# Products of the whole array issued as four column quarters, with a new order of the kernel's work

## The diff under test

The products kv, q (in their f16 form), gates, skip and rec are each issued as four matmuls of 32 output partitions in place of one of 128, over the same moving data. `probs` holds seven steps in place of five; to make room, `th`, `alpha` and `tc_sb` become views of `wqkv_t`, and `hst` a view of `ut`. In the second attention, chunk 0 is split: groups 0 and 1 come after chunk 1, groups 2 and 3 at the very end. The durations and the clock rule of the model are changed, and with them `PICKS` is a new sequence, and the banks differ.

```diff
 VW = 32
 NBANK = 8
 OWN_SLOTS = 4
-NB = 5
+NB = 7
 RELU_BUFS = 6
 WARM_UP = 4
 SCALE = 1.0 / HD ** 0.5
...
 
 
 UNITS = [(0, c, g) for c in range(NCH) for g in range(NG)] \
-    + [(1, c, g) for c in (1, 2, 0, 3) for g in range(NG)]
+    + [(1, c, g) for c, first, last in ((1, 0, 4), (0, 0, 2), (2, 0, 4), (3, 0, 4), (0, 2, 4)) for g in range(first, last)]
 STEPS = [(u, j) for u, (_, c, _) in enumerate(UNITS) for j in range(key_tiles(c))]
 FIRST = [next(s for s, (v, _) in enumerate(STEPS) if v == u) for u in range(len(UNITS))]
 LAST = [max(s for s, (v, _) in enumerate(STEPS) if v == u) for u in range(len(UNITS))]
...
 WEIGHT = {
     "weights": (220, [("DVE", 331)]), "wgate": (120, [("ACT", 200)]), "squares": (0, [("DVE", 2600)]),
     "bias": (1300, [("DVE", 200), ("POOL", 3500)]),
-    "stats": (0, [("DVE", 2050)]), "norm": (0, [("POOL", 3560)]), "turn": (440, [("ACT", 480)]),
+    "stats": (0, [("DVE", 2050), ("POOL", 1230)]), "norm": (0, [("POOL", 2230)]), "turn": (440, [("ACT", 480)]),
     "gate": (1810, [("DVE", 395), ("ACT", 250)]), "pick": (0, [("DVE", 1550)]),
     "kv": (1720, [("DVE", 605)]), "choose": (0, [("DVE", 1020)]), "q": (1720, [("ACT", 570), ("DVE", 667)]),
-    "qout": (0, []), "qin": (0, []), "kpack": (0, [("ACT", 560), ("POOL", 900)]), "keys": (220, [("ACT", 480)]),
+    "qout": (0, [("SP", 410)]), "qin": (0, [("SP", 2770)]), "kpack": (0, [("ACT", 560), ("POOL", 900)]), "keys": (220, [("ACT", 480)]),
     "gates": (1305, [("ACT", 677)]), "bsum": (0, [("POOL", 1225)]), "dev": (0, [("POOL", 2780)]),
     "scan": (0, [("DVE", 1315), ("POOL", 1220)]), "skip": (1321, [("ACT", 730)]), "rec": (870, [("DVE", 604)]),
     "add": (0, [("POOL", 1225)]), "dpack": (0, [("ACT", 305), ("POOL", 380)]), "dkeys": (220, [("ACT", 480)]),
-    "oev": (0, [("ACT", 477)]), "fin": (440, [("DVE", 630), ("POOL", 690)]), "out": (0, []),
-    "size": (0, [("DVE", 3600)]), "halve": (0, [("POOL", 1800)]), "flip": (0, [("SP", 100)]),
-    "join": (0, [("DVE", 290), ("POOL", 720)]), "row": (100, [("ACT", 180)]),
+    "oev": (0, [("ACT", 477)]), "fin": (440, [("DVE", 630), ("POOL", 690)]), "out": (0, [("SP", 1900)]),
+    "size": (0, [("DVE", 3600)]), "halve": (0, [("POOL", 1800)]), "flip": (0, [("SP", 1700)]),
+    "join": (0, [("DVE", 290), ("POOL", 720)]), "row": (100, [("ACT", 180), ("SP", 1270)]),
 }
 HALVED = {"gate": (613, WEIGHT["gate"][1]), "kv": (1305, WEIGHT["kv"][1]),
           "q": (1305, WEIGHT["q"][1])}
 
 TO_READER, TO_PE, TO_NEXT = 205, 240, 130
-TURN_MODE, ROW_TRIP, QUERY_TRIP = 97, 2300, 6000
-LANDING = {"flip": 5000}
-FIRST_X, FIRST_W = 5500.0, 7600.0
+TURN_MODE, ROW_LANDS, QUERY_WRITTEN, QUERY_LANDS = 97, 1400, 1850, 1900
+LANDING = {"flip": 3000}
+FIRST_X, FIRST_W = 5500.0, 8200.0
 EXP, EXP_COLUMN = 44, 0.846
 WARM_SPARE, WARM_WORK = 200, 217
 
 
-STRETCH, KEEPS, WAKES = 3413.3, 2400.0, 1480.0
+STRETCH, KEEPS, WAKES, PARTS = 3413.3, 2400.0, 1480.0, 4
 
 
 def width(s):
...
     if e[0] == "split":
         return 0, "full", [("ACT", 826), ("DVE", 930)]
     if e[0] in HALVED and len(e) > 2 and e[1:3] not in SINGLE:
-        return HALVED[e[0]][0], "full", HALVED[e[0]][1]
+        return HALVED[e[0]][0], "full" if e[0] == "gate" else "columns", HALVED[e[0]][1]
     if e[0] == "pick" and e[1:3] == (0, 0):
         return 0, "full", [("DVE", 800)]
     if e[0] in ("kk", "vv"):
...
     if e[0] == "warm":
         return WARM_WORK * e[2], "full", []
     if e[0] == "gates":
-        return WEIGHT["gates"][0], "full", [[("ACT", 677), ("POOL", 1340)], [("DVE", 660)], [("ACT", 677)]][e[2]]
+        return WEIGHT["gates"][0], "columns", [[("ACT", 677), ("POOL", 1340)], [("DVE", 660)], [("ACT", 677)]][e[2]]
     pe, then = WEIGHT[e[0]]
-    return pe, "columns" if e[0] == "row" else "full", then
+    return pe, "columns" if e[0] in ("row", "skip", "rec") else "full", then
 
 
 def freed_by(e):
 
-    return 0 if e[0] in ("fin", "gates", "bias", "skip") else -1
+    return 0 if e[0] in ("fin", "gates", "bias", "skip", "row") else -1
 
 
 def unit_no(l, c, g):
...
         self.ended, self.free, self.bank = {}, [0.0] * NBANK, {}
         self.halves = [0.0, 0.0]
         self.mode = self.past = None
-        self.stretch, self.streamed, self.full = FIRST_W - 1.0, 0.0, True
+        self.stretch, self.streamed, self.full, self.slow = FIRST_W - 1.0, [STRETCH] * PARTS, True, 0
+
+    def turn_over(self, t):
+
+        while t >= self.stretch + STRETCH / PARTS:
+            seen = sum(self.streamed)
+            self.slow += not self.full
+            if self.full and seen < KEEPS:
+                self.full, self.slow = False, 0
+            elif not self.full and self.slow >= PARTS and seen >= WAKES:
+                self.full, self.streamed = True, [STRETCH] * PARTS
+            self.stretch, self.streamed = self.stretch + STRETCH / PARTS, self.streamed[1:] + [0.0]
 
     def run(self, t, work):
 
         while True:
-            while t >= self.stretch + STRETCH:
-                self.full = self.streamed >= (KEEPS if self.full else WAKES)
-                self.stretch, self.streamed = self.stretch + STRETCH, 0.0
+            self.turn_over(t)
             if work < 1e-6:
                 return t
             pace = 1.0 if self.full else 0.5
-            d = min(self.stretch + STRETCH - t, work / pace)
-            self.streamed += 0.97 * d * pace
+            d = min(self.stretch + STRETCH / PARTS - t, work / pace)
+            self.streamed[-1] += 0.97 * d * pace
             work -= d * pace
             t += d
 
     def run2(self, t, work, use):
         end = t + work / (1.0 if self.full else 0.5)
         gain = max(0.0, end - max([t] + self.halves)) * (1.0 if self.full else 0.5)
-        self.streamed += gain
+        self.streamed[-1] += gain
         return end
 
     def start(self, e):
...
             if (j == 0 and k == 0 and ("row", u) not in ended) or (s >= NB and ("pv", s - NB) not in ended):
                 return None
             if j == 0 and k == 0:
-                t = max(t, ended["row", u] + ROW_TRIP)
+                t = max(t, ended["row", u] + ROW_LANDS)
             return max(t, sorted(self.free)[1])
         if e[0] == "pv":
             u, j = STEPS[e[1]]
...
         if e[0] == "fin":
             return max(t, ended["oev", e[1]] + TO_PE) if ("oev", e[1]) in ended else None
         if e[0] == "out":
-            return 0.0 if ("fin", unit_no(1, e[1], NG - 1)) in ended else None
+            done = ("fin", unit_no(1, e[1], NG - 1))
+            return ended[done] + TO_NEXT if done in ended else None
         if e[0] == "join":
             return 0.0 if not e[1] or ("row", e[1] - 1) in ended else None
         if e[0] == "row" and ("join", e[1]) not in ended:
...
             l, c, g = UNITS[e[1]]
             if ("keys", l, c) not in ended or ("qin", l, c, g // 2) not in ended:
                 return None
-            t = max(t, ended["keys", l, c] + TO_PE, ended["qin", l, c, g // 2])
+            t = max(t, ended["keys", l, c] + TO_PE, ended["qin", l, c, g // 2] + QUERY_LANDS)
             if kind_of(e) == "diff":
                 if ("dkeys", l, min(c, 2) - 1) not in ended:
                     return None
...
             before = ("add", e[2], 1) if e[1] == 1 else ("fin", NG * e[2] + NG - 1)
             return max(t, ended[before] + TO_NEXT) if before in ended else None
         if e[0] == "qin":
-            return max(t, ended["qout", e[1], e[2], e[3]] + QUERY_TRIP)
+            return max(t, ended["qout", e[1], e[2], e[3]] + QUERY_WRITTEN)
         back = TO_PE if weights(e, None)[0] else TO_NEXT
         return max([t] + [ended[x] + LANDING.get(x[0], back) for x in needs(e)])
...
 PICKS = (
-    "g6b66666a6666666a665666666665666666655222222e22652226222226225652422650255005022542525220522052522050122220125",
...
-    "02120220102220102202102202122020101401110a00c0d00010100110a0100101a001001a00a10010103001000111c133",
+    "6666666ea666b6666656666666566666666552622266225226222525562224555220520225522500202222455220210222501222252011",
...
+    "0120220102201102010200143020100201010201200210010014010010101010013010301111113133",
 )
...
 
         sk = wqkv_n[:, 0:TC, :]
 
-        th = sb("th", [P, QW])
-        alpha = sb("alpha", [P, QW])
+
+        th, alpha, tc_sb = [wqkv_t[:, :, :].rearrange("p a d -> p (a d)")[:, n * QW:(n + 1) * QW] for n in range(3)]
         keep = wqkv_n[:, TC:6, :].rearrange("p r d -> p (r d)")
         inp = th
 
-        tc_sb = sb("tc_sb", [P, QW])
-        hst = sb("hst", [P, 2, QW])
+        hst = ut
         y_rec = tc_sb
 
         ps = pb("ps", [P, NBANK, QW])
...
 
             products = [(0, 0), (0, 1), (1, 0)]
 
+            def quarters(to, kept, streamed, start, stop):
+
+                for n in range(0, P, VW):
+                    last = mm(to[n:n + VW, :], kept[:, n:n + VW], streamed, start=start, stop=stop)
+                return last
+
             def turn(e):
                 _, l, c, dc = e
```

(43 more changed lines are left out.)

## The computation

```python
def _L0_ffn_ref(x, W_gate, W_qkv):            # 16 heads of 16
    gating = softmax(x @ W_gate.T)
    indicator = one_hot(argmax(gating))
    gating_top1 = indicator * max(gating)
    q, k, v = split(x @ W_qkv.T, 3)
    k_shared = einsum('bth,bthd->btd', indicator, k)
    v_shared = einsum('bth,bthd->btd', gating_top1, v)
    att = softmax(where(causal, einsum('bhqd,bkd->bhqk', q, k_shared) / 4, -inf))
    return einsum('bhqk,bkd->bhqd', att, v_shared)

def _L0_attn_ref(x, gamma, beta, W_in, b_in, W_out, b_out, W_skip, b_skip):
    u = layernorm(x, gamma, beta)
    delta, b_proj, c_proj = split(u @ W_in + b_in, 3)
    h_t = (1 - sigmoid(delta_t)) * h_(t-1) + sigmoid(delta_t) * b_proj_t
    y_t = h_t * tanh(c_proj_t)
    return y @ W_out + b_out + x @ W_skip + b_skip

x = x + 0.5 * _L0_ffn_ref(_layernorm(x), W_gate, W_qkv)
x = x + _L0_attn_ref(_layernorm(x), ...)
x = x + 0.5 * _L0_ffn_ref(_layernorm(x), W_gate, W_qkv)
```

## The kernel as it stood

| | before |
|---|---|
| median of 3 runs (lowest to highest) | 818.98 us (818.9 to 889.2) |
| profiled execution, its own time | 815.48 us |
| its span | 813.8 us |
| mean granted TensorE clock | 0.994 |
| TensorE (PE) busy | 790.5 us, 97% |
| VectorE (DVE) busy | 695.8 us, 86% |
| ScalarE (ACT) busy | 688.9 us, 85% |
| GpSimd (POOL) busy | 309.9 us, 38% |
| share of TensorE in the chain that ended last | 77% |

### Its profile

The page is one execution under the profiler, slowest core; times in us unless marked ns, Lnnn a source line. Parts: engine busy times, 40 slices in busy tenths (PEclk is TensorE's granted clock), DMA queues, the critical chain, the costliest instruction groups (busy, mean ns, idle before and its releaser), DMA issues.

```text
span 813.8 us, 19497 instructions
## 1 busy us (share of the span) xinstructions
PE 790.5 (97%) x7129; PEld 308.7 (38%) x7129; DVE 695.8 (86%) x1613; ACT 688.9 (85%) x1012; POOL 309.9 (38%) x608
## 2 busy tenths in 40 slices
PE   8999989999999999999999999999999999999997
PEld 7644434433333333324234544433334433223221
DVE  5889978999999989999838989999998899999900
ACT  2258978969999798798989898889997988999996
POOL 4355444622216250365356458521153252011010
PEclk9999989999999999999999999999999999999999
DMA  6220012110001001210121021100001100000000
GB/s 194 67 66 3 2 27 63 32 51 18 2 2 27 2 2 27 66 20 10 27 66 29 2 41 53 27 28 2 2 15 52 30 28 27 2 2 1 2 1 27
DMA packets 41055, 23.30 MB, mean 29 GB/s; under 512 B 24944, under 2 KB 40960, under 8 KB 40960
## 3 DMA queue, kind: packets, MB, share of 16 engines
q1 hardware_dynamic: 39872, 20.99, 9.9%
q10 hardware_dynamic: 1088, 1.07, 0.4%
HBM read 10.24 MB, written 6.29 MB: 20 GB/s over the span
## 4 chain that ended last, share of the span: by engine, by line
PE 77%; ACT 8%; DVE 7%; issue 4%; DMA 2%; POOL 1%; SPq 1%; POOLq 0%; ACTq 0%; DVEq 0%
PE ps L1828 27%; PE ps L1816 16%; PE ps L1792 16%; ACT probs L1266 6%; PE ps L1689 4%; PE ps L1787 2%; PE ps L1748 2%; PE ps L1694 2%; DVE mxp L1508 2%; PE ps L1802 1%; DVE mxp L1504 1%; PE ps L1755 1%; DMA q_t<-m_row 1%; ACT relu L1250 1%; PE ps L1762 1%
## 5 line engine op out<-in xcount | busy, mean ns | idle before, releaser
L1266 ACT ACTIVATE probs<-ps 128x1024 f32<-128x1024 f32 (+4 forms) x663 | 538.3, 887 | 54.0 <-PE ps L1816 50.4
L1828 PE MATMUL ps<-probs,v_l 128*32 128x512 f32 (+3 forms) x2560 | 295.4, 541 | 3.7 <-POOL probs L959 2.9
L1502 DVE TENSOR_REDUCE mxp<-ps 128x1 f32<-128x512 f32 x384 | 240.7, 683 | 13.0 <-PE ps L1792 9.7
L1792 PE MATMUL ps<-k_tl,q_t 48*128 48x128 f16 (+2 forms) x1792 | 227.2, 273 | 1.0 <-DVE mxp L1508 0.2
L1816 PE MATMUL ps<-q_t,k_tl 50*128 50x512 f16 (+3 forms) x1280 | 220.2, 351 | 7.9 <-ACT probs L1266 2.4
L959 POOL TENSOR_SCALAR_AFFINE_SELECT probs<-probs 128x256 f32<-128x256 f32 (+1 forms) x192 | 91.6, 485 | 190.0 <-ACT probs L1266 189.5
L1792 PEld LDWEIGHTS ps<-k_tl,q_t 48*128 48x128 f16 x1792 | 103.7, 94 | 106.8 <-DVE mxp L1502 22.0
L1498 DVE CUSTOM_DVE_ANT_0 ps<-ps,relu 128x256 f32<-128x256 f32 (+1 forms) x256 | 136.0, 585 | 5.5 <-PE ps L1792 4.2
L1816 PEld LDWEIGHTS ps<-q_t,k_tl 50*128 50x128 f16 x1280 | 62.7, 93 | 188.2 <-ACT probs L1266 103.0
L1508 DVE TENSOR_REDUCE mxp<-ps 128x4 f32<-128x512 f32 x192 | 121.3, 684 | 11.3 <-PE ps L1792 10.6
L1250 ACT ACTIVATE relu<-ps 128x512 f32<-128x512 f32 x192 | 106.2, 614 | 12.0 <-PE ps L1792 11.5
(11 more groups left out here) (194 smaller groups left out, 640.9 us busy)
## 6 DMA issues: line engine op xcount, KB each, us to landing
q_t<-q_scratch SPq DMA_DIRECT2D x96, 64.0 KB, 2.2
q_scratch<-q_part SPq DMA_DIRECT2D x16, 256.0 KB, 2.2
out_dram<-x_sb SPq DMA_DIRECT2D x4, 512.0 KB, 3.0
x_sb<-in_L_attn_x_dram SPq DMA_DIRECT2D x3, 512.0 KB, 5.0
q_t<-m_row SPq DMA_DIRECT2D x64, 4.0 KB
wqkv_n<-in_L_ffn_W_qkv_dram ACTq DMA_DIRECT2D x1, 768.0 KB, 5.3
w_in_sb<-in_L_attn_W_in_dram SPq DMA_DIRECT2D x1, 384.0 KB, 5.3
x_sb<-in_L_attn_x_dram ACTq DMA_DIRECT2D x1, 256.0 KB, 3.4
```

Source lines behind the costliest of these rows:

```text
L1266: last = a_.activation(out[:, done:done + banks], scores, ACT.Exp, scale=SCALE / LIFT ** 2)
L1502: last = v_.tensor_reduce(mxp[:, par, hh // 2, i, slot:slot + 1], bank_of(e)[:, :], axis=AX, op=ALU.max)
L1792: last = mm(bank[:, col:col + w], q_rows(ROWS_X, c, g, hh, i * P, P), keys, start=not masked, stop=not masked or i == TC - 1)
L1828: last = mm(out_bank[VW * hh:VW * hh + VW, P * i:QW], v_l[:, l, kt, :], probs[:, s % NB, hh, P * i:QW], start=j == 0, stop=j == key_tiles( ...
```

## Expected

The prediction took TensorE to bound the kernel almost throughout, apart from the last stretch. From 819 us it took 3.5 for quartering, 3 for clock and 4 for overlap in the new order: 808.5 us, range 796 to 823.

## Timing with the edit

The kernel now needs 2.8% less time.

| | before | changed |
|---|---|---|
| median (lowest to highest) | 818.94 us (816.12 to 889.2, 4 runs) | 795.11 us (793.56 to 796.75, 4 runs) |
| profiled execution, its own time and span | 815.48 us, 813.8 us | 794.50 us, 792.8 us |
| TensorE busy, idle | 790.5 us, 23.3 us | 778.0 us, 14.8 us |
| mean granted TensorE clock | 0.994 | 0.992 |
| share of TensorE in the chain that ended last | 77% | 89% |

The ratio is 0.972, interval 0.9685 to 0.9756: faster by 2.8%. (The highest run of before, 889.2 us, is a slow one and is not in the ratio.) The ratio on record is not the quotient of the medians, here 0.971, and the two differ by up to 0.4% further down; both are given.

The account below looks back on a forecast made before the run.

Parts of the forecast that it names:

- What quartering removes is the drain where a whole-array product stands beside a sum: At perhaps half of 70 products beside sums, quartering removes a drain of some 0.1 us: 3 to 4 us.
- Quarters cost what whole products did.: On TensorE, four f16 quarters need 0.125 us, hiding under 512 columns and matching 256, if the column groups stream side by side.
- The strongest rival: In f16 quarters, a shared feed doubles 288 products of 0.24 us and 96 of 0.12: near 890 us; over 2% slower 0.09.
- Clock: half of 5.5 us comes back.: Granted clock of 0.91 in 20 us and 0.94 in 61 us cost 1.8 and 3.7 us; half may return: 3 us.
- Short units of the first chunk at the end and seven held steps let exponentials and sums overlap better: 3 to 5 us.: First-chunk units at the end, plus seven held steps: better overlap of exponentials and sums, worth 3 to 5 us.
- The aliased buffers add no wait that I see.: Buffers made views of others were expected to add no visible wait; no time was subtracted or added for them.

Follow-up runs that it names:

- the run with five steps: The changed kernel with five steps held in place of seven, 30 score groups put off, its banks kept: 812.80 us, ratio 0.9982 to the kernel before.

## Afterwards

### Why the prediction was wrong

Forecast were 808.5 us and 796 to 823 us; measured were 795.1 us and a gain of 23.8 us where 10.5 were forecast. The direction was right, and the sum had the wrong parts. (The 819 us before are from one chip and few executions; the same kernel took 813.7 and 813.0 us on two others, and the ratio on record is 0.972.)

The main cause of the gain is the new order of the work (with the banks that go with it), in which TensorE waits less and needs fewer fillers. With the old order kept and everything else of the change in place the kernel took 817.9 us against 813.7 us before on the same chip; with the new order and whole-array products it took 795.7 us. TensorE's idle time goes with the order: 23.3 us before and 22.8 in the first of these, 14.8 in the changed kernel and 14.6 in the second. Of the 21.0 us between the profiled spans, 8.5 are idle time and 9.2 filler products. How it gains is shown best against the kernel before without 29 of its 45 filler products, which took as long as the kernel before: of the 21.8 us between its span (814.6 us) and that of the changed kernel (792.8 us), 27.8 - 14.8 = 13.0 us are idle time of TensorE, 3.5 us are clock (mean 0.988 and 0.992: 9.8 and 6.3 us lost), and 5.3 us are shorter busy time that no run takes apart. Fewer changes of form are not it: 776 and 773.

Step by step:

- **"What quartering removes is the drain where a whole-array product stands beside a sum ... at perhaps half of 70 products: 3 to 4 us."** This step failed by its count. The price was about right, though the rows it was drawn from don't show it: at the full clock another whole product of 512 columns starts 0.216 us after one, scores or maxima start 0.312 us after it, 0.096 us more. But whole products seldom stand beside a sum. In the kernel before 21 changes of form are between the whole array and column tiles, and 211 between the whole array and row tiles. Among scores and maxima a quartered product still makes two changes, and scores or maxima start 0.321 us after the first of four quarters, so nothing is saved; before a sum or another quartered product 0.216 us pass. With the new order the traces hold 783 changes with whole products and 773 with quarters, ten fewer and not 35, which is 1 us by an estimate from the 0.096. Undoing the quarters in the new order cost 0.5 us by the medians (on another chip), and adding them in the old order won nothing (ratio 1.0037). The Trainium skill's "TensorEngine Tiling (Array Packing)", section Key Properties, says that changing the tiling mode, and not just the tile, drains TensorE. The trace agrees, and row tiles to column tiles is as much a change as row tiles to the whole array: after a score of 512 columns a sum starts 0.308 us later, a whole product 0.310.

- **Quarters cost what whole products did.** Right: 0.245 and 0.125 us for four quarters of 512 and 256 columns, against 0.240 and 0.122 for whole products. The strongest rival, that four groups reading the same data run at half speed, did not occur. The Trainium skill's "TensorE: Matmul & The Clock Gate", section Part 3, has column tiles of the array running at the same time; the trace agrees, for f16 and four tiles of the same moving data.

- **Clock: half of 5.5 us comes back.** Failed. It fell for 20 us of start-up to a mean of 0.83 where it had been 0.91 (window 21 to 41 us), held at 1.00 from 102 to 163 us where it had been 0.94, and the mean over the kernel went from 0.994 to 0.992, 6.3 us lost for 4.9. Nothing came back in the profiled execution.

- **"Short units of the first chunk at the end and seven held steps let exponentials and sums overlap better: 3 to 5 us."** This term, the new order's worth, was mis-sized, and it is the step that put the time outside the range. I read the order's worth off the last 24 us and the idle 6.3 us there. But at the 16th of 32 units the changed kernel was already 12.6 us ahead, and at the 8th 6.6 us. With whole products in the new order the gain was 18.0 us by the medians (813.7 to 795.7) and 19.6 by the ratio of 0.9759 (interval 0.9694 to 0.9824): that is the order as a whole, with the seven held steps it uses, against 3 to 5 us forecast.

- **Why I took the order's room for small.** TensorE was busy 97%, which left 23.3 us of idle time. Of the 12.3 us of fillers I counted only a part, at the end. Without 29 of them the old order showed 27.8 us idle and no gain in time, so most fillers stood for waiting under another name. The room for an order, as an estimate from the page alone, was idle and fillers together: 23.3 + 13.9 = 37.2 us, where the changed kernel has 14.8 + 4.7 = 19.5. About half of it came back, and such an estimate would have put the low end of the range near 782 us.

- **"The aliased buffers add no wait that I see."** Held, so far as it was tested: with the buffers, the views and the quarters together in the old order the ratio was 1.0037 (1.0004 to 1.007).

How narrow such an order is: from the changed kernel 30 of its 576 score groups were put off behind the next sum, with all banks kept. When those were the groups that held a sixth or seventh step, it took 812.8 us, partly by a lower granted clock (807.0 to 809.7 us at 0.993 to 0.995), and of the 20.3 us by which its profiled span is longer, 15.5 were lost over the six units that hold 23 of the groups; when they were 30 others with four or five steps open, 815.7 us, and TensorE's wait for exponentials rose from 2.1 to 15.3 us. Scores issued late make the exponential late, so it frees its PSUM bank late, and TensorE, which takes its work in the written order, stands before the next scores or maxima that were dealt this bank. The last step is read from the order and from these waits, which are 13.2 of the 14.8 us of idle time added. So the gain hangs on scores coming early in many places, and the run with five steps doesn't show that seven are needed: an order searched for five was not tried in place of one damaged to fit them. Nor is it shown which of the new durations, the clock rule, the seven steps or the split chunk let a better order be found. The waits for the mask and for two DMAs, 6.7 us before and absent after, fit the model's changed landing times and GpSimd durations, but that is argued and not tested.

### What to carry to other kernels

On a kernel whose order is written out, take as the room for a new order the bounding engine's idle time and its filler work together, over the whole span and not its last stretch; here about half came back. Fillers can be waiting in disguise: here taking 29 of them out won nothing, and only an order with less waiting did. Whether recasting a product's form saves a change is counted from its neighbours in the order before it is priced. Moving even 5% of the score groups of a tight order can cost the whole of a 2.8% gain.

### What the runs showed of the hardware

Four f16 column quarters of the array, each with its own 32 columns of weights and all streaming the same 512 columns, took 0.245 us of busy time in all, 0.005 us more than one whole product, and at the full clock 0.216 us from start to start, the same as one, though they are four times the matmuls and weight loads. The weight load time of the whole kernel didn't rise with them: 306.9 us busy for 8349 loads, against 307.4 us for 7101 in the same order with whole products.

A change between whole array, row tiles and column tiles costs 0.096 us after a whole product of 512 columns (0.312 for 0.216 us from start to start), and 0.105 us after four quarters (0.321 for 0.216). Ten such changes fewer, in 783, could not be seen in the time.

Executions of one kernel differ by the granted clock: the kernel before took 811.2 to 811.5 us at a mean of 0.997 and 818.5 to 819.1 us at 0.985.
